# A recurrent kernel's setup: layout and low parts on GpSimd, layer 1 of block 0 in the recurrence's banks, block 1's products from step 2

### Which function is being tuned?

```python
# x: (32, 512, 512), cond: (32, 512), w0, wx, wh: (512, 512), b: (512,), float32
ys = cond / sqrt(512)
d = rsqrt((ys * ys) @ (w0 * w0) + 1e-8)
x = x + ((x * ys[:, None, :]) @ w0) * d[:, None, :]        # layer 0
xw = x @ wx + b                                            # layer 1
h = cond
for t in range(512):
    h = tanh(xw[:, t] + h @ wh)                            # the recurrence
    hs[:, t] = h
return x + hs
```

### What was edited?

- GpSimd copies each float32 weight into the order of the split parts (`lay_w0`, `lay_wx`, `lay_wh`), squares chunks 2 and 3 of w0, scales one of four groups of block 0's input, and makes x1's low parts for block 0. ScalarE's scaled copies of wx and wh go; VectorE makes a low part as laid x factor - hi, for w0 in one operation in place of four.
- VectorE's maximum over half of w0 becomes one over a quarter, and ScalarE takes another quarter.
- Block 1's input is loaded before wh and not behind it, and is transposed in part earlier.
- Layer 1 of block 0 is summed in the recurrence's two PSUM banks and the two of the states (`first_ps`), in another order; step 0 waits for the evictions of the recurrence's banks.
- Block 1's layer 0 begins in step 2, with half columns, and steps 3 to 8 have seven wide matmuls (step 3 twelve half-width ones and one wide). `keep_clock` stays in steps 0 and 1.

```diff
+        first_ps = [*(rec[:].rearrange("p m v c -> p (m v c)") for rec in rec_ps),
+                    *(h_ps[:, cs].rearrange("p c t b -> p (c t b)") for cs in HALVES)]
...
+        FIRST_GROUPS = (0, 3, 1, 2)
+        EARLY_COLS, LATE_COLS, ALL_COLS = slice(0, COLS // 2), slice(COLS // 2, COLS), slice(0, COLS)
+        SECOND_LAYER0 = ([("hh", m, k, LATE_COLS) for m in range(3) for k in range(FC)] +
+                         [(kind, m, k, ALL_COLS) for kind, m in (("lh", 0), ("hl", 0), ("lh", 1), ("hl", 1), ("lh", 2), ("hl", 2),
+                                                                 ("hh", 3), ("lh", 3), ("hl", 3)) for k in range(FC)])
+        SECOND_LAYER0_AT = {2: [("hh", m, k, EARLY_COLS) for m in range(3) for k in range(FC)],
+                            3: SECOND_LAYER0[:13], 4: SECOND_LAYER0[13:20], 5: SECOND_LAYER0[20:27], 6: SECOND_LAYER0[27:34],
+                            7: SECOND_LAYER0[34:41], 8: SECOND_LAYER0[41:]}
...
             load_weight(wx_raw, wx, wx_in)
+            load(1)
             load_weight(wh_raw, wh, wh_in)
...
+            def lay_wx(k):                               # GpSimd; lay_w0, lay_wh likewise
+                pool.wait_ge(wx_in, NQ * 16)
+                g.tensor_copy(part_chunks(wx_laid, k), raw_chunks(wx_raw, k)).then_inc(wx_laid_ready, 1)
+            def w_square(k):
+                pool.wait_ge(w0_in[1], NQ * 16)
+                g.tensor_tensor(part_chunks(w_sq, k), raw_chunks(w0_raw, k), raw_chunks(w0_raw, k),
+                                ALU.mult).then_inc(w_sq_late_ready, 1)
...
                 if i_is(i, -2):
+                    lay_w0(0)
+                    lay_w0(1)
+                    scale_zeroth(3)
+                    w_square(2)
+                    w_square(3)
+                    lay_w0(2)
+                    lay_w0(3)
                     return
                 if i_is(i, -1):
+                    for k in range(FC):
+                        lay_wx(k)
+                    lay_wh(0)
+                    for m in range(FC):
+                        x1_low(0, m, 0)
+                    for k in range(1, FC):
+                        lay_wh(k)
                     for grp in range(NG):
                         scale_first(grp)
...
             def wh_low(k):                               # VectorE; wx_low likewise
                 dve.wait_ge(wh_hi_ready, k + 1)
-                dve.wait_ge(wh_scaled_ready, k + 1)
-                v.tensor_tensor(wh_lo[:, k, :], wh_scaled[:, k, :], wh_hi[:, k, :], ALU.subtract).then_inc(wh_ready, 1)
+                dve.wait_ge(wh_laid_ready, k + 1)
+                v.scalar_tensor_tensor(out=wh_lo[:, k, :], in0=wh_laid[:, k, :], scalar=wh_up, in1=wh_hi[:, k, :],
+                                       op0=ALU.mult, op1=ALU.subtract).then_inc(wh_ready, 1)
...
             def setup_layer1():
                 dve.wait_ge(bound_part, 6)
+                wx_low(0)
                 for m in range(FC):
                     scale_out(0, m, 0)
                     scale_out(0, m, 1)
-                    scale_step(WH, m)
                     x1_sum(m)
+                for k in range(1, FC):
+                    scale_step(WH, k - 1)
+                    wx_low(k)
+                scale_step(WH, 3)
+                turn_in(1, 0, 1)
                 scale_step(WH, 4)
...
                     x_abs_sum(1, 0)                      # ScalarE, block -1
+                    x_abs_sum(1, 1)
                     act.wait_ge(scale_part[WX], UP_PART)
-                    wx_high(0)
-                    wx_high(1)
-                    x_abs_sum(1, 1)
+                    for k in range(FC):
+                        wx_high(k)
                     x1_high(0, 0, 0)
-                    wx_high(2)
-                    wx_high(3)
-                    x1_high(0, 1, 0)
+                    act.wait_ge(wh_in, NQ * 16)
+                    for m in range(1, FC):
+                        w_abs_sum(WH, wh_raw, wh_lo, m - 1)
+                        x1_high(0, m, 0)
+                    w_abs_sum(WH, wh_raw, wh_lo, FC - 1)
                     x_abs_sum(1, 2)
-                    x1_high(0, 2, 0)
                     x_abs_sum(1, 3)
-                    x1_high(0, 3, 0)
-                    for k in range(FC):
-                        wx_scale(k)
                     act.wait_ge(scale_part[WH], UP_PART)
-                    for k in range(FC):
+                    wh_high(0)
+                    x_abs_sum(2, 0)
+                    for k in range(1, FC):
                         wh_high(k)
-                        wh_scale(k)
                     for m in range(FC):
                         xw_out(0, m, 0)
-                    x_abs_sum(2, 0)
...
+                high(0)                                  # TensorE, first_layer1
+                low_weight(0)
+                for k in range(1, FC):
+                    high(k)
+                low_weight(1)
+                setup_max_sum(WH)
+                low_weight(2)
+                low_weight(3)
                 for m in range(FC):
                     for k in range(FC):
                         pe.wait_ge(x1_lo_ready, k + 1)
-                        mm(mm_ps[m][:], wx_hi[:, k, cols(m)], x1_lo[:, k, :], start=False, stop=False)
+                        last = mm(first_ps[m], wx_hi[:, k, cols(m)], x1_lo[:, k, :], start=False, stop=(k == FC - 1))
+                    last.then_inc(xw_done, 1)
...
-                        if s < 3:
+                        if s < 2:
                             if s == 0:
-                                pe.wait_ge(xw_ready, FC)
+                                pe.wait_ge(bound_part, BOUND_OPS + 4)
                             keep_clock()
                         second_layer0(s)
```

More of the change, by code:

```diff
@@ L151, in cond_resid_kernel @@
         setup_ps = h_ps[:, :, 0, :]
-        max_ps = [rec_ps[k][:, 0, 0, 0:1] for k in (0, 0, 1, 0)]
+        first_ps = [*(rec[:].rearrange("p m v c -> p (m v c)") for rec in rec_ps),
+                    *(h_ps[:, cs].rearrange("p c t b -> p (c t b)") for cs in HALVES)]
+        max_ps = [rec_ps[0][:, 0, 0, 0:1], rec_ps[0][:, 0, 0, 0:1], rec_ps[1][:, 0, 0, 0:1], mm_ps[0][:, 0:1]]
         def x_max_ps(n):
-            return mm_ps[3][:, 0:1] if n >= 2 else rec_ps[1][:, 0, 0, 0:1]
+            if n == 0:
+                return rec_ps[1][:, 0, 0, 0:1]
+            return mm_ps[1 if n == 1 else 3][:, 0:1]
         def high_half(column):
@@ L167, in cond_resid_kernel @@
         w_abs_done = {w: sem(f"w_abs_done{w}") for w in (W0, WX, WH)}
-        w0_half_max, d_part, ys_first_ready = sem("w0_half_max"), sem("d_part"), sem("ys_first_ready")
+        w0_last_max, d_part, ys_first_ready = sem("w0_last_max"), sem("d_part"), sem("ys_first_ready")
         zeros_ready, ones_ready = sem("zeros_ready"), sem("ones_ready")
         stored = [sem(f"stored{k}") for k in range(2)]
-        cond_ready, ys_sq_ready, w_sq_ready, d_var_ready, d_root_ready = (
-            sem(n) for n in ("cond_ready", "ys_sq_ready", "w_sq_ready", "d_var_ready", "d_root_ready"))
+        cond_ready, ys_sq_ready, w_sq_ready, w_sq_late_ready, d_var_ready, d_root_ready = (
+            sem(n) for n in ("cond_ready", "ys_sq_ready", "w_sq_ready", "w_sq_late_ready", "d_var_ready", "d_root_ready"))
         var_done = sem("var_done")
@@ L175, in cond_resid_kernel @@
         MAX_PART, EXP_PART, UP_PART, DOWN_PART = 3, 4, 6, 7
-        w0_hi_ready, w0_ready, wx_hi_ready, wx_scaled_ready, wh_hi_ready, wh_scaled_ready, wh_ready = (
-            sem(n) for n in ("w0_hi_ready", "w0_ready", "wx_hi_ready", "wx_scaled_ready", "wh_hi_ready", "wh_scaled_ready",
-                             "wh_ready"))
+        w0_hi_ready, w0_ready, wx_hi_ready, wh_hi_ready, wh_ready = (
+            sem(n) for n in ("w0_hi_ready", "w0_ready", "wx_hi_ready", "wh_hi_ready", "wh_ready"))
+        w0_laid_ready, wx_laid_ready, wh_laid_ready = (sem(n) for n in ("w0_laid_ready", "wx_laid_ready", "wh_laid_ready"))
+        xs_first_dve, xs_first_pool = sem("xs_first_dve"), sem("xs_first_pool")
         dve_done = sem("dve_done")
@@ L311, in block_body @@
                 store(i, 0)
-            for n in range(1, STAGES):
+            for n in range(2, STAGES):
                 load(n)
@@ L367, in scale_first, with lay_w0, lay_wh, scale_zeroth @@
                                 ALU.mult).then_inc(xs_ready, 1)
+            def lay_w0(k):
+                pool.wait_ge(w0_in[k // 2], NQ * 16)
+                g.tensor_copy(part_chunks(w0_laid, k), raw_chunks(w0_raw, k)).then_inc(w0_laid_ready, 1)
+            def lay_wx(k):
+                pool.wait_ge(wx_in, NQ * 16)
+                g.tensor_copy(part_chunks(wx_laid, k), raw_chunks(wx_raw, k)).then_inc(wx_laid_ready, 1)
+            def lay_wh(k):
+                pool.wait_ge(wh_in, NQ * 16)
+                g.tensor_copy(part_chunks(wh_laid, k), raw_chunks(wh_raw, k)).then_inc(wh_laid_ready, 1)
+            def w_square(k):
```

(180 more changed lines are left out.)

56 lines of the change are left out of this document (18 added, 38 removed).

### What does the profiler show before the change?

How to read it: one execution, slowest core, us unless ns; L and a number is a source line. 1 busy time by engine, 2 the same in 40 slices (tenths; PEclk the granted TensorE clock), 3 DMA queues, 4 the chain that set the end, 5 groups by cost and what they waited for, 6 DMA issues and landing times.

```text
span 1160.3 us, 48639 instructions
## 1 busy us (share of the span) xinstructions
PE 1145.7 (99%) x19676; PEld 762.9 (66%) x19676; DVE 1029.5 (89%) x4443; ACT 754.3 (65%) x2861; POOL 597.6 (52%) x502
## 2 busy tenths in 40 slices
PE   8999999999999999999999999999999999999997
PEld 5466666666666666666666666666666666666664
DVE  7989899999888999889999898998998989988887
ACT  6976666666666666666666666666666666666542
POOL 0366555555655556555455555455555555565420
PEclk9999999999999999999999999999999999999999
DMA  9223323123323123323223323223323222311111
GB/s 208 50 57 75 75 58 74 41 56 75 75 57 75 45 51 75 75 57 75 50 46 74 75 57 75 56 46 69 75 57 75 60 48 62 75 26 34 39 39 38
DMA packets 140192, 73.45 MB, mean 63 GB/s; under 512 B 7232, under 2 KB 138432, under 8 KB 139968
## 3 DMA queue, kind: packets, MB, share of 16 engines
q1 hardware_dynamic: 139040, 70.22, 27.3%
q10 hardware_dynamic: 928, 0.13, 0.1%
HBM read 36.77 MB, written 33.55 MB: 61 GB/s over the span
## 4 chain that ended last, share of the span: by engine, by line
PE 94%; ACT 2%; DVE 1%; SPq 1%; DMA 1%; issue 0%; ACTq 0%; DVEq 0%
PE rec_ps L1225 21%; PE mm_ps L1077 18%; PE mm_ps L1079 18%; PE mm_ps L1078 18%; PE rec_ps L1206 18%; DMA x_rows<-in_x_dram 1%; DVE pre_hi L754 1%; ACT h_parts L891 0%; SPq L276 0%; DVE pre L762 0%; SPq L292 0%; PE mm_ps L1162 0%; PE mm_ps L1152 0%; PE mm_ps L1156 0%; SPq L268 0%
## 5 line engine op out<-in xcount | busy, mean ns | idle before, releaser
L891 ACT ACTIVATE h_parts<-pre 128x64 f16<-128x64 f32 x1024 | 253.9, 248 | 388.8 <-DVE pre L762 384.6
L1206 PEld LDWEIGHTS rec_ps<-h_parts,wh_lo 128*128 128x128 f16 x8192 | 279.0, 96 | 128.8 <-ACT h_parts L891 18.0
L754 DVE SCALAR_TENSOR_TENSOR pre_hi<-rec_ps,downs,xw 128x64 f32<-128x64 f32 x1022 | 243.0, 279 | 88.6 <-PE rec_ps L1225 72.6
L1225 PE MATMUL rec_ps<-h_parts,wh_hi 128*128 128x64 f16 x8192 | 321.0, 193 | 0.0
L1206 PE MATMUL rec_ps<-h_parts,wh_lo 128*128 128x32 f16 x8192 | 286.8, 177 | 1.4 <-ACT h_parts L891 0.4
L1225 PEld LDWEIGHTS rec_ps<-h_parts,wh_hi 128*128 128x128 f16 x8192 | 270.1, 97 | 0.0
L771 DVE TENSOR_TENSOR h_parts<-h_ps,h_parts 128x64 f16<-128x64 f32 x1022 | 219.0, 216 | 29.3 <-ACT h_ps L892 5.2
L762 DVE SCALAR_TENSOR_TENSOR pre<-rec_ps,downs,pre_hi 128x64 f32<-128x64 f32 x1022 | 238.4, 275 | 0.0
L338 POOL TENSOR_TENSOR xs<-x_t,ys_unit 128x512 f32<-128x512 f32 x120 | 152.3, 1270 | 147.2 <-ACT x_t L872 147.2
L344 POOL TENSOR_TENSOR xs_lo<-xs,xs_hi 128x512 f16<-128x512 f32 x124 | 143.3, 1157 | 152.5 <-ACT xs_hi L851 152.5
L892 ACT ACTIVATE h_ps<-pre 128x64 f32<-128x64 f32 x1024 | 212.8, 208 | 0.0
(11 more groups left out here) (128 smaller groups left out, 1057.1 us busy)
## 6 DMA issues: line engine op xcount, KB each, us to landing
out_dram<-y_rows SPq DMA_DIRECT2D x252, 128.0 KB, 2.4
x_rows<-in_x_dram SPq DMA_DIRECT2D x124, 256.0 KB, 5.4
x_rows<-in_x_dram SPq DMA_DIRECT2D x8, 128.0 KB, 4.0
w_raw<-in_L_cond_weight_dram SPq DMA_DIRECT2D x8, 128.0 KB, 4.6
wx_raw<-in_L_cond_Wx_dram SPq DMA_DIRECT2D x4, 256.0 KB, 6.9
wh_raw<-in_L_cond_Wh_dram SPq DMA_DIRECT2D x4, 256.0 KB, 9.6
out_dram<-y_rows SPq DMA_DIRECT2D x4, 64.0 KB, 1.7
out_dram<-y_rows SPq DMA_DIRECT2D x6, 32.0 KB, 1.6
```

The lines of the kernel that those rows point to most:

```text
L754: v.scalar_tensor_tensor(out=pre_hi[:, HALVES[half]], in0=rec_ps[half][:, :, 0, 0:B], scalar=first_down[:] if i_is(n, 0) else wh_down, in1 ...
L891: a.activation(h_parts[:, HALVES[half], 0, :], pre[:, HALVES[half]], ACT.Tanh).then_inc(h_hi_ready[half], 1)
L1206: mm(rec_ps[half][:, m % 2, 1, 0:B], wh_lo[:, k, cols(m)], h_parts[:, k, 0, :], start=(m % 2 == 0 and k == 0), stop=False, skip_group_chec ...
L1225: last = mm(rec_ps[half][:, m % 2, :, 0:B], wh_hi[:, k, cols(m)], h_parts[:, k, :, :], start=False, stop=(m % 2 == 1 and k == FC - 1), ski ...
```

### How long did it take before?

| | us |
|---|---|
| median of 3 runs | 1162.12 (1161.93 to 1162.97) |
| profiled execution, its own time | 1162.16 |
| its span in the trace | 1160.3 |
| TensorE busy | 1145.7 (99%) |
| VectorE busy | 1029.5 (89%) |
| ScalarE busy | 754.3 (65%) |
| GpSimd busy | 597.6 (52%) |

### What did the forecast say?

The prediction took the serial recurrence, about 2.17 us a step, to set the end, so only step 0's start and steps 2 to 8 could move: 1162.1 - 0.5 - 1.3 = 1160.3, set at 1160.2 us, range 1158.2 to 1162.2.

### What happened to the run time?

New time over old: 1.0021, so close to no change.

| | before | after |
|---|---|---|
| median, us (13 runs each) | 1162.57 (1161.84 to 1163.01) | 1165.01 (1164.07 to 1165.88) |
| ratio | | 1.0021, 95% interval 1.0014 to 1.0029 |
| profiled execution, us (its span) | 1162.16 (1160.3) | 1164.63 (1162.8) |
| wh's factor written, us | 35.65 | 43.98 |
| first tanh of step 0, us | 46.48 | 50.95 |

The kernel became slower by 2.4 us. In the two traces the recurrence starts 4.47 us late; the new order in block 0 wins back 1.08 us by step 9 (4.47 to 3.39), and 0.9 us more comes back by the last step (3.39 to 2.51). Most of that last part comes in small pieces, 0.02 to 0.03 us in each of the 31 later blocks, with an edit that neither the list of the change nor the prediction counts: at a block's first step VectorE now begins its first sum when two of the block's four evictions of layer 1 are done, and not all four.

What follows compares the result with a forecast made beforehand.

Steps and rivals of the forecast that it cites:

- GpSimd's extra work fits in its idle time: Setup before the recurrence: GpSimd's added operations were taken to fit where it idles; no cost was given for them.
- near 39.3 us: Setup: estimated time of wh's factor, with four high parts and one maximum of 0.62 us each on ScalarE.
- the later load and the woven maxima: Setup: wh lands near 28.2 us, behind block 1's input; its four maxima are woven between x1's high parts.
- 0.5 us gained: Start of step 0: some 5 us of copies leave ScalarE, most is given back, evictions run from 42.5 to 45.2.
- The way to the other side: Setup: waiting for wh's late maxima, at a low clock, delays the first step 2 to 3 us; 1163.5 us; slower: 0.08.
- 1.3 us gained: Block 0, steps 3 to 8: seven wide products in place of eight, 6 x 0.21 us gained.
- near 2.2: Block 0, step 2: with twelve half-width products its length was to stay near 2.2 us.
- nothing in it is edited: After block 0: the serial recurrence, about 2.17 us a step, was taken as unedited, so no time changes there.

### Why was the prediction wrong?

**The main cause.** The changed kernel is slower because the work handed to GpSimd ran beside VectorE's operations on two SBUF tensors and held them up, on the way to the recurrent weight's scale factor, which starts the chain that ends the setup. With GpSimd's copies of w0 and wx left out (and with them the order that they make) and x1's low parts back on VectorE, the kernel took 1159.45 us, against 1165.01 with the whole change and 1162.6 to 1162.8 for the kernel before. Each part alone took 1162.38 us (no copies) and 1161.88 us (low parts on VectorE): they add up, 2.6 + 3.1 us for 5.6.

**The step that failed: "GpSimd's extra work fits in its idle time".** I checked whether GpSimd had time, not whether its operations leave VectorE alone, and summed VectorE's work by durations measured while GpSimd was idle. An x1 sum (VectorE adds x to layer 0's product; x1 is the result) took 0.75 us alone and 1.75 beside GpSimd's x1 low part; w0's low parts 1.05 us beside GpSimd's copies and 0.70 without them; three low parts of xs, the scaled input, 3.06 us against 1.88. The Trainium skill, page "SBUF — State Buffer", section "Who interferes with whom", says that a VectorE instruction with two SBUF inputs contends with a GpSimd instruction that reads SBUF, and that the later one blocks. The traces agree on the block: the held-up x1 sum ended 0.54 us after GpSimd's operation, and where copies and low parts took turns, each low part ended 0.54 us after the copy before it and each copy 0.47 us after the low part before it, which makes the 1.01 to 1.03 us of a pair. On the order they agree in part. With both parts taken back, an x1 sum that began 0.13 us before a copy (28.11 and 28.24 us) took its 0.75 us, and the copy 1.09 in place of 0.61; but the sums held up by the low parts had begun 0.04 to 0.05 us before these (32.26 and 32.31 us), so the earlier recorded start did not win there, and no run shows why.

**The mis-sized term: the factor, "near 39.3 us".** It came at 43.98 us (35.65 before). Without the two delays it came at 38.23, so what I had counted for it, the later load and the woven maxima, 3.7 us, was if anything too much (2.6 us); contention was the missing term, 5.75 us in the traces. The gain behind the factor I had roughly right: the first tanh followed by 6.97 us in four of the five traces with the changed setup (10.83 before).

**"0.5 us gained" at the start of step 0.** It was 4.47 us lost in the traces (good to about a microsecond: an unedited setup ended 1.1 us apart in two of them). ScalarE did lose 5 us of copies, but it then idled 2.77 us for the factor: an engine relieved of work gains nothing while the wait in front of it grows. Without the two delays the first tanh came at 45.20 us, 1.28 us earlier than before.

**The way to the other side.** The prediction named VectorE's wait for wh's late maxima with a low clock, 2 to 3 us, and 1163.5 us. The wait is real (1.31 us), and taking the maxima earlier, with one low part of wx moved behind the factor, brought the kernel from 1165.01 to 1163.22 us. But the maxima were late mostly because the x1 sums ahead of them were. The low clock was there too (a mean of 0.68 from 40 to 45 us), but off the path, by a tenth of a microsecond: TensorE's sum of the maxima was done at 43.28 us, and VectorE came to it at 43.40, from its own low part of wx, which itself ran beside GpSimd's copies of wh. With the full clock in that stretch (no copies of w0 and wx, low parts on VectorE) the way from the first reduction of the maxima to the factor took 3.71 us, against 3.78.

**Steps 2 to 8, "1.3 us gained": right but for 0.2 us.** Put into the kernel before on its own, the new order took it from 1162.58 to 1161.53 us; in the traces it gave 1.08 us, by steps of 2.38 in place of 2.59 us, with step 2 at 2.28 in place of the "near 2.2" of the forecast.

**After block 0, "nothing in it is edited".** One wait is: at a block's first step VectorE's first sum needs two of the block's four evictions of layer 1 in the changed kernel, and all four before. Before, that sum of block 6 began at 257.56 us, behind the last eviction's end at 257.53; after, at 260.78, ahead of its end at 260.79. Over the 31 later blocks this goes with some 0.75 us gained, in every trace with the changed kernel's blocks and not in the one with block 0's new order alone. It was not run by itself, and it hides part of the loss.

**What stays open.** Contention at two more places was not tried away: two products of xs beside GpSimd's squares (1.44 and 1.08 us, 0.68 each before) and three low parts of wx beside its copies of wh (0.83 to 0.99 us, against 0.75). Single steps near 347, 778 and 986 us differ between the traces of before and after, by 0.15 to 0.2 us either way. Whether the load order by itself costs anything was not tried; in the changed kernel ScalarE reached wh at 32.13 us, 3.2 us after GpSimd's first copy of it had begun, so it did not wait for that load.

### What carries over to other kernels?

Before work moves to an idle GpSimd, list the VectorE operations that will run beside it: here those with two SBUF inputs, and a few small ones with one, took up to nearly the length of GpSimd's operation more (an x1 sum 1.00 us more beside one of 1.16), and their old durations are not theirs any longer. If those operations lie on the path, as the two stages of this setup did, the move costs more than it frees. And look for the value that the relieved engine waits for next: here a factor written by the engine that the move slowed down.

### What did the runs show of the hardware?

- A held-up VectorE operation shows as a longer duration and not as idle time: none of VectorE's waits in the changed kernel's trace names GpSimd, and the x1 sum is recorded as busy for 1.75 us.
- VectorE's operations with one input in PSUM were not held up: `pre_hi`, a 64-element operation on PSUM and SBUF, took 0.28 us (0.47 for two) at 50.26 us, in the middle of two GpSimd products of 49.65 to 52.15 us, and 0.28 with GpSimd idle (257.56 us in the kernel before). A reduction of one SBUF tensor (0.68 us at 13.71, for half of what took 1.21 before) was not held up either.
- One SBUF input is no safeguard for every operation: a scaling of 128x128 (`ys_unit`) took 0.58 us beside a GpSimd copy that had begun 0.11 us earlier, and 0.23 in the kernel before; where the two began together at 11.03 us (the run with the maxima earlier) it took 0.23, and that copy with the next 1.25 us in place of 1.16.
- GpSimd is held up as well: its scaling of one group of x took 1.78 us beside VectorE's, against 1.27 in the blocks, and its copies 1.03 us against 0.58 to 0.61.
